# Layer 2's attention: every other copy of the transposed probabilities on ScalarE instead of VectorE

**Profiler page.** One profiled execution on the slowest core, in us unless ns is written; L12 is line 12 of the kernel. 1 busy time (PEld: TensorE's weight loads), 2 busy tenths in 40 slices (PEclk: granted clock), 3 DMA queues, 4 the chain that ended last, 5 costly groups with the idle time before them and its releaser, 6 DMA issues.

```text
span 855.4 us, 12641 instructions
## 1 busy us (share of the span) xinstructions
PE 703.7 (82%) x3938; PEld 538.1 (63%) x3938; DVE 598.0 (70%) x1664; ACT 409.7 (48%) x857; POOL 331.0 (39%) x336
## 2 busy tenths in 40 slices
PE   3586999788899997723599977877989999999993
PEld 1375999566667775602599865544327777777772
DVE  5343789667887776775899967998762366666674
ACT  2355777345555655422365633332553245555540
POOL 2113222277789984001000003776352134443421
PEclk9768899699999999965699997999995599999995
DMA  3587998453332000000500013300400000000000
GB/s 109 175 277 247 289 285 252 120 151 81 94 110 72 1 1 25 1 0 1 172 2 1 2 69 115 108 25 1 99 0 1 1 1 4 4 5 4 5 4 6
DMA packets 45180, 62.47 MB, mean 73 GB/s; under 512 B 6178, under 2 KB 26746, under 8 KB 43962
## 3 DMA queue, kind: packets, MB, share of 16 engines
q1 hardware_dynamic: 45114, 61.67, 23.9%
HBM read 43.24 MB, written 16.32 MB: 70 GB/s over the span
## 4 chain that ended last, share of the span: by engine, by line
PE 50%; DVE 18%; POOL 11%; issue 10%; DMA 5%; ACT 4%; SPq 3%; POOLq 0%; DVEq 0%; ACTq 0%
PE ps L1641 8%; PE ps L1669 7%; PE ps L1661 7%; POOL PT L636 4%; PE ps L1630 3%; DMA relpos<-arenaB 3%; POOL hl_more L658 3%; POOL hl L658 2%; DVE PR L1292 2%; PE ps L1760 2%; PE ps L1631 2%; PE ps L1632 2%; PE ps L1762 2%; PE ps L1761 2%; DVE PT L1105 2%
## 5 line engine op out<-in xcount | busy, mean ns | idle before, releaser
L735 ACT ACTIVATE PR<-Sx,smin 128x256 f32<-128x256 f32 (+1 forms) x264 | 102.4, 447 | 59.6 <-DVE smin L1090 58.8
L1641 PE MATMUL ps<-in_front,PR 128*128 128x128 f32 x656 | 111.5, 296 | 1.0 <-ACT PR L735 0.7
L1661 PE MATMUL ps<-v,PT 128*128 128x96 f32 x768 | 105.5, 283 | 4.8 <-DVE PT L1105 4.8
L636 POOL TENSOR_TENSOR PT<-PR,arenaA 128x512 f32<-128x512 f32 x64 | 94.0, 1475 | 38.0 <-DVE PR L1292 35.5
L1661 PEld LDWEIGHTS ps<-v,PT 128*128 128x128 f32 x768 | 99.1, 202 | 7.4 <-DVE PT L1105 7.2
L1641 PEld LDWEIGHTS ps<-in_front,PR 128*128 128x128 f32 x656 | 78.9, 151 | 29.3 <-issue 25.4
L1105 DVE COPY PT<-ps 128x512 f32<-128x512 f32 x132 | 90.5, 685 | 5.7 <-PE ps L1641 5.3
L1300 DVE TENSOR_TENSOR hl<-PT,hh 128x512 fp32r<-128x512 f32 x64 | 68.7, 1074 | 36.0 <-ACT hh L853 32.5
L735 ACT ACTIVATE PR<-ps,smin 128x512 f32<-128x512 f32 x64 | 43.9, 688 | 97.6 <-DVE smin L1096 70.5
L1096 DVE TENSOR_REDUCE smin<-ps 128x1 f32<-128x512 f32 x64 | 43.3, 678 | 65.4 <-PE ps L1632 65.4
L587 POOL TENSOR_TENSOR rstd<-veps,mhalf 128x4 f32<-128x4 f32 x16 | 16.4, 1026 | 154.6 <-DVE veps L1026 154.6
(11 more groups left out here) (312 smaller groups left out, 1514.6 us busy)
## 6 DMA issues: line engine op xcount, KB each, us to landing
relpos<-arenaB SPq DMA_DIRECT2D x48, 256.0 KB, 3.9
arenaB<-relpos SPq DMA_DIRECT2D x48, 256.0 KB, 3.8
arenaA<-cwd SPq DMA_DIRECT2D x14, 512.0 KB, 5.2
ring<-in_f_dram SPq DMA_DIRECT2D x24, 256.0 KB, 3.7
arenaA<-qpd SPq DMA_DIRECT2D x24, 192.0 KB
arenaA<-kpd SPq DMA_DIRECT2D x24, 192.0 KB
ring<-in_g_dram SPq DMA_DIRECT2D x16, 128.0 KB, 2.2
qpd<-ring SPq DMA_DIRECT2D x8, 192.0 KB, 3.4
```

Source lines behind the costliest of these rows:

```text
L636: nc.gpsimd.tensor_tensor(PT[:, j % 2, :], PR[:, j % 2, :], cwB[:, e, 512 * n:512 * n + 512], ALU.mult).then_inc(m["scaled"], 1)
L735: ins = nc.scalar.activation(PR[:, u % 2, k * w:(k + 1) * w], src[:, k * w:(k + 1) * w], ACT.Exp, bias=smin[:, u % 2, k:k + 1], scale=-1.0)
L1641: ins = nc.tensor.transpose(TP[u % 2][:, P * k:P * k + P], PR[:, u % 2, P * k:P * k + P], ident[:])
L1661: ins = nc.tensor.matmul(OB[grp % 2][:, 9 * hh:9 * hh + WIDE], pt, v9[:, a:a + WIDE], start=(jt == 0), stop=(jt == last))
```

**Timings so far.**

| what | us |
|---|---|
| median of 3 runs (lowest, highest) | 863.31 (860.96, 863.87) |
| profiled execution, its own time | 857.21 |
| its span in the trace | 855.4 |
| layer 2's units in the trace (first to last copy) | 418 to 501, about |
| 440 to 460: busy TensorE matmul, TensorE weight load | 18.74, 18.15 of 20.00 |
| 440 to 460: busy VectorE, ScalarE | 18.89, 12.25 of 20.00 |
| 440 to 460: granted TensorE clock | 1.00 |

**Computes.**

```python
def _L2_xattn_ref(x, encoder_output, mask, WQ, WK, WV, WO):
    ...
    scores = jnp.einsum('bhqd,bhkd->bhqk', q, k) / SQRT_DK
    future = jnp.triu(jnp.ones((s, s), jnp.int32), 1)
    m = mask[:, None, :, None] + future[None, None, :, :]
    scores = jnp.where(m != 0, NEG, scores)
    attn = jax.nn.softmax(scores, axis=-1)
    ctx = jnp.einsum('bhqk,bhkd->bqhd', attn, v).reshape(b, s, d)
    return ctx @ WO
...
x = x + jnp.tanh(g_xattn[2]) * _L2_xattn_ref(_layernorm(x, axis=-1), ctx_1024, mask_BxS2_ik0, ...)
```

**Modification.** The table of who copies gives layer 2's 48 copies to ScalarE and VectorE in turn, beginning with ScalarE at unit 0. Layer 3 had that already and keeps it. Layers 0 and 1 keep VectorE. N8 is 48, N1 is 4.

```diff
-COPIER = ["V"] * (2 * N8 + N1) + ["AV"[i % 2] for i in range(N3)]
+COPIER = ["V"] * (N8 + N1) + ["AV"[i % 2] for i in range(N8 + N3)]
```

**Effect.** Change in run time: +2.2%.

The changed kernel took 880.63 us (median of 4 runs, 878.35 to 884.41), the kernel before in the same comparison 862.13 us (4 runs, 857.95 to 863.87). The ratio is 1.0223, 95% interval 1.0187 to 1.026. A second comparison gave 1.0194 (1.0128 to 1.0261). So the change costs 17 to 18.5 us.

The account below looks back on a forecast made before the run. TensorE was taken to bound layer 2, with a new loop adding 28 us less 7 us of hidden finish stalls: +21, perhaps nearer +15. It took +18 on the median 863.3: 881 us, range 869 to 890.

Parts of the forecast that it names:

- TensorE sets the pace of layer 2 before the change: Layer 2's attention: TensorE works nearly without pause, 3.07 us per two units, with 1.7 us of stalls per two tiles.
- The circle closes and no longer fits: Layer 2: scores, minima, exponentials, ScalarE's copy, weigh, next scores form a loop that must fit in 3.07 us but exceeds it.
- The rival: Layer 2: ScalarE starts exponentials earlier, the loop fits, only finish stalls go: 856.5 us; chance of over 0.3% faster 0.08.
- The size of the circle: 4.1 and 4.6 us: Layer 2's loop with 256 and 128 keys; pairs grow by 1.0 us (16 pairs) or 1.55 us (8), 28 us together.
- the case for +15: Layer 2: nearer +15 us if the restarted weigh costs under 1.13 us or the clock's slow start hides some.
- The finishes' 7 us hide in the new waits: Layer 2: stalls at VectorE's tile finishes, 7 us over eight tiles, vanish inside the loop's waits, turning 28 into +21 us.
- Lighter VectorE work can win up to 7 us: Layer 2: finish stalls of 1.7 us per two tiles, 7 us over eight, are the most that lighter VectorE work can win.
- Nothing after layer 2 changes: Layers after layer 2: unstated in the prediction, whose +21 us sum held only layer 2's terms.

**Why the time came out as predicted, though two terms were wrong.**

The main cause: in layer 2 ScalarE's copy of a unit's transposed probabilities (a unit is 512 score columns) stands in its list behind the exponentials of the unit two later. That closes a circle of scores, row minima, exponentials, copy and weigh (the multiplication by the values), which takes 3.64 us (256 keys) or 4.18 us (128 keys) where TensorE needs 3.07 us for two units. With only the order of the two turned round, and the copies still on ScalarE, the kernel took 861.11 us against 861.99 before (ratio 0.9997, 0.9965 to 1.003); with the change as it is, 879 to 881 us. With every copy still on VectorE, and every second one made to wait for the same exponentials, it took 886.46 us. The order costs the time, not the engine.

The forecast was 881 us and the median 880.63. The direction and the circle were foreseen; that the number fits so well is luck, since two misses cancel. The steps, one by one:

- **TensorE sets the pace of layer 2 before the change.** Right: 3.07 us for two units, with short stalls at the finishes, where VectorE divides a tile of 128 rows by its row sums.
- **The circle closes and no longer fits.** Right, down to its members. The rival, that a freed VectorE lets the exponentials come early enough, did not occur: from scores to their end it stayed 2.25 us (2.26 before). The Trainium skill, on the page "PSUM — Partial Sum Buffer" in the section "Engine vs sequencer instructions", says that the queues of ScalarE and VectorE are strict first in, first out. The trace agrees: the transposes of one copied unit end at 464.05, but ScalarE copies it at 465.27, after exponentials that it could begin only at 464.46.
- **The size of the circle: 4.1 and 4.6 us.** Missed, it was 3.64 and 4.18. The part from scores to the end of the exponentials was right (2.26 forecast, 2.25 measured; 2.78 both times). The copy and its semaphores were put at 0.71 us; from the end of the exponentials (465.37) to the waiting weigh (465.90) it was 0.53, as the copy begins 0.10 us before the exponentials' recorded end and takes 0.57. The restarted weigh was put at 1.13 us, a row of the chain that ends with its last matmul; the next scores' weights already load 0.86 us after its start, beside those matmuls. So a pair grows by 0.57 us (16 pairs) or 1.11 us (8 pairs), 18 us together where 28 were forecast. The forecast had named a cheaper restart as the case for +15.
- **The finishes' 7 us hide in the new waits.** Nearly right: in two tiles (12 units) four circles of 3.64 and two of 4.18 make 22.92 us, and two tiles took 23.14, so 0.22 us of the former 1.7 is left. Per two tiles the change costs 4.5 in the circles less 1.5 in the finishes, 3.0 us, and layer 2 grew by 12.5 us, where the forecast's sum had 21 and the forecast took 18.
- **Lighter VectorE work can win up to 7 us.** That was a bound, and as a price of the rival it was wrong. With the circle broken and 24 copies off VectorE two tiles took 20.02 us instead of 20.15, and the layer 82.9 instead of 83.0. At a finish VectorE works through finish, minima and a copy in that order, and TensorE waits for the copy: 2.79 us from the finish to the waiting weigh, and 2.78 before. Fewer copies elsewhere do not shorten that row.
- **Nothing after layer 2 changes.** This stood in the sum without a word, and the profiles speak against it. Layer 3's attention took 10.1 us more in each of three profiles, and the granted clock was below 0.97 for 68 us at its start instead of 44. That is 64.8 us instead of 41.0 counted as time at half speed; an estimate from these two, with TensorE setting the pace throughout, is 11.9 us lost. This and the oversized circle happened to cancel.

The profiles add up: 12.5 us in layer 2 and 10.1 in layer 3 are 22.6, and the mean span rose from 856.5 (two profiles) to 879.2 (three), by 22.7. The medians of all runs differ less, by 17.0 and 18.5, so that in them only 4.5 to 6 us are left beside layer 2's 12.5. For the other executions the granted clock is known as a mean over the whole execution, not by stage. It was 0.884 to 0.898 in thirteen executions of the kernel before (854.5 to 865.3 us; 0.894 and 0.890 in its two profiles) and 0.878 to 0.894 in nine of the changed kernel, whose fastest, 873.39 us, had the 0.894. So the time at low clock varies from execution to execution as well, and the few profiles do not show that every execution has 44 or 68 us. Why the stretch is 44 us in one kernel, 68 in another and 84 with ScalarE copying the odd units instead of the even ones stays open, and so does whether the change causes it. It is not the length of layer 2: with the added wait layer 2 took 109.5 us, and the stretch was 44.

**What to carry to other kernels.**

Before moving work to an idle engine, look at what stands ahead of it in that engine's list, and follow what that in turn waits for; if the path comes back to the moved work's consumer, add up the circle and compare it with the pace of the engine that leads. Put an operation whose input is ready early, and whose output is wanted soon, ahead of one whose input comes late: here that order alone was worth 18 us, 12.6 of them in layer 2 itself (82.9 against 95.5 us). And taking work from an engine that is 94% busy need not help: with the order right, 24 copies fewer on VectorE won 0.1 us in layer 2, since TensorE's stalls came from a row of VectorE's own list, finish and minima ahead of the copy, that stayed as long as it was. The Trainium skill, page "Perfetto Trace Analysis", section "Optimizing Scalar/DVE Operations", says that moving some work to ScalarE may make sense if VectorE is saturated; busy time alone (18.89 of 20 us here) did not show whether that would help.

**What the runs showed of the hardware.**

- The same copy of 128x512 f32 from PSUM to SBUF took 0.57 to 0.60 us on ScalarE and 0.69 us on VectorE.
- At the start of layer 3's attention the clock was granted at 0.50, which is the level of 1.2 GHz, with TensorE busy 16.00 of 16.00 us, in the changed kernel for three windows of 16 us. Full work did not bring it back at once. In the 4 us ahead of the fall TensorE had been busy 1.05 us (kernel before) and 1.85 us (changed kernel). The low stretch had the same length in the profiles of one kernel (68 us three times, 44 twice) and another in kernels whose code there is the same.
- A stage can take another time though none of its instructions changed: two kernels with identical instructions in layer 3 spent 186.6 and 204.4 us there, with the clock low for 44 and 84 us.
